# GpSimd waits for each step's five gathers to land before it issues the next five

## The chip, the cores and the metric

The kernel runs on one core of one Trainium2 chip. The metric is the time of one execution on the device in microseconds (us): the median of three timed runs is 8906.44 us for the kernel before.

The engines are named as in the profile: PE is TensorE's matmul, PEld its weight load, DVE is VectorE, ACT is ScalarE, POOL is GpSimd and SP is SyncE, which here only issues transfers. L605 is line 605 of the kernel before.

## The reference

A graph of 12,500 nodes (64 values each) and 400,000 edges (32 values each), sorted by target node. Layer 0 computes a message for each edge from its target, its source, its own values and a global vector, sums the messages over the target and updates the node; a layer norm follows. Two convolutions of layer 1 sum transformed rows of the source nodes over the target, each with a batch norm, and a last layer norm ends it.

```python
all_feat = jnp.concatenate([x[dst], x[src], edge_attr, u_per_node[dst]], axis=-1)
msg = jax.nn.relu(all_feat @ W1 + b1)
agg = jax.ops.segment_sum(msg, dst, num_segments=x.shape[0])
...
x = _layernorm(x + relu(concat(x, agg, u) @ W2 + b2))
...
msg = h[src] + edge_attr_emb_src                 # twice, h = x @ W + b
agg = jax.ops.segment_sum(msg, dst, num_segments=n_nodes) + h
```

The change touches the part `x[src] @ W1` of the first formula: the rows of the product are looked up by the source of each edge.

## The kernel before

The products of all nodes with the source half and the target half of W1 are made once and stored in HBM as `b_tab` (12,544 rows of 96 floats: 64 of the product, 32 zeros) and `a_tab`. Then comes the gather stage, pass 0 over the edges, which is what the change touches.

The edges are cut into 3125 tiles of 128, and five tiles (S = 5) form a step: 625 steps. A unit is two steps (k = 0 and 1), and 16 steps make a cycle. For each step

- POOL issues five indirect transfers (L605). Each takes 128 rows of 384 bytes from `b_tab`, by the indices in `index`, into one fifth of `rows[:, us, k]`. All five count on one semaphore, `rows_in[us][k]`, by 16 each.
- PE multiplies the edge values `eat` with the edge weights (L732, L733) into a PSUM bank.
- DVE waits for both and adds them in place (`add_step`, L1199).
- SP, once both steps of a unit are added, stores the unit to `q_tab` (L461) and loads the indices (L433) and edge values (L435) of the unit that is three units further on.

`rows`, `index` and `eat` have four slots of one unit each (us = 0 to 3). So the only things for which POOL waits, once for each unit, are the store of the unit that was in the slot four units before (`q_out`) and the arrival of the indices (`index_in`), both at L602 and L603.

Beside this stage the same engines build a dense matrix of edge counts, for layer 1. In cycles 1 to 37 DVE makes one-hot tiles before and after each add (`make_hot`, L1208, four instructions a step), PE multiplies them (L749, 32 matmuls a step), ACT copies the results (L978, eight copies a step), and SP stores what eight steps made, as two transfers of 3136 KB each (`store_pair`, L454, tensor `adj`), twice in a cycle: behind the add of the cycle's second and of its tenth step, with the q_tab store and the loads that stand there issued first.

Between the eighth and the ninth step POOL also issues 148 gathers of source indices (L617), on which the matrix's building waits. After the gather stage come sums over windows of edges (read back from `q_tab`), the node update, and the two convolutions, which read `adj` twice. These are not touched.

Every engine works through its own list in the order in which it is written; nothing reorders it. Semaphores alone tie the lists together.

Of the kernel before, what the change touches and what calls it, by code (L numbers as in the profile page):

```python
# [6 lines left out]
S = 5  # L7
# [39 lines left out]
def build(nc, a, out):  # L47
# [3 lines left out]
    with ctx:  # L51
# [3 lines left out]
        def sem(name):  # L55
            return ctx.enter_context(nc.semaphore(name))
# [206 lines left out]
        rows_in = [[sem(f"rows_in{u}_{k}") for k in range(2)] for u in range(4)]  # L263
# [303 lines left out]
        def _(pool):  # L567
# [28 lines left out]
            def gather_step(c, uu, k):  # L596
                us = uu % 4
                if k == 0:
                    use = c * 2 + uu // 4
                    if not (isinstance(use, int) and use == 0):  # L600
                        pool.wait_ge(q_out[us], use * 16)
                    pool.wait_ge(index_in[us], use * 16 + 16)  # L602
                    pool.nop(nofuse=True)  # L603
                for s in range(S):
                    nc.gpsimd.indirect_dma_start(  # L605
                        rows[:, us, k, S - 1 - s, :], None, b_tab[:, :],
                        bass.IndirectOffsetOnAxis(ap=index[:, us, 1 - k, s:s + 1], axis=0)).then_inc(rows_in[us][k], 16)

            for uu in range(CU):
                for k in range(2):  # L610
                    gather_step(0, uu, k)
                if uu == 3:
                    pool.wait_ge(src_out, 16)
                    pool.wait_ge(windows_known, 1)
                    pool.wait_ge(masks_made, 1)
                    for j in range(AB):
                        nc.gpsimd.indirect_dma_start(  # L617
                            win_lo[:, j, :], None, src_rows[:, :],
                            bass.IndirectOffsetOnAxis(ap=a_source[:, j:j + 1], axis=0)).then_inc(source_in, 16)
            with pool.Fori(1, CYCLES) as c:  # L620
                for uu in range(CU):
                    for k in range(2):
                        gather_step(c, uu, k)
            gather_step(CYCLES, 0, 0)

            for h in range(2):
# [878 lines left out]
```

## Time and profile before

| | before |
|---|---|
| median of 3 runs | 8906.44 us (8906.11 to 8907.19) |
| the profiled execution's own time | 8909.25 us |
| its span | 8907.4 us |
| POOL busy | 3992.7 us (45%) |
| DVE busy | 5129.2 us (58%) |
| PE busy | 5245.3 us (59%) |
| ACT busy | 2066.8 us (23%) |
| gathers of L605 | 3125, 955 ns mean, from 232.8 to 4356.0 us |
| transfers | 2113.78 MB, 237 GB/s over the span |

Busy time is a share of the whole span. The gather stage is the first half of it; POOL's share is high there and low behind it, and PE's is the reverse. Register, semaphore and issuing instructions don't count as busy, so that an engine which issues transfers back to back shows less than full.

### The profile page before, as it was taken

To read this page: it belongs to the slowest core of one execution; us is meant where nothing else is said; L and a number is where in the kernel's file an instruction comes from. 1 tells how busy PE (TensorE), PEld (TensorE's weight loads), DVE (VectorE), ACT (ScalarE), POOL (GpSimd) and SP (SyncE) were. 2 spreads that over 40 slices of the span, in tenths; PEclk is the share of its full clock that TensorE was granted. 3 is DMA by queue.
4 is the path that set the end of the run, shared out by engine and by line. 5 is a ranking of instruction groups with operands and counts; after the bars stand their busy time and mean duration, and the time that the engine had idled before them with its cause. 6 is when DMAs were issued, how large, how long until landed. Compare 5 with 4: busy or idle time off the path is not lost.

```text
span 8907.4 us, 146520 instructions
## 1 busy us (share of the span) xinstructions
PE 5245.3 (59%) x52767; PEld 4213.5 (47%) x52767; DVE 5129.2 (58%) x5849; ACT 2066.8 (23%) x5133; POOL 3992.7 (45%) x3983
## 2 busy tenths in 40 slices
PE   2146666666666666666200000121899999999997
PEld 2023333333333333333100000111899999999996
DVE  2147777777777777777499999999101112001113
ACT  0035555555555555555000000000000000000001
POOL 3777777777777777777522222444000110001111
PEclk7555555555555555555555555555999999999998
DMA  4136666676767666666644444433899999999996
GB/s 111 41 99 225 224 222 229 212 237 209 239 211 235 216 229 219 224 226 219 189 154 152 149 152 152 134 121 121 336 373 367 383 382 358 374 382 363 382 382 261
DMA packets 933510, 2113.78 MB, mean 237 GB/s; under 512 B 661392, under 2 KB 732646, under 8 KB 838462
## 3 DMA queue, kind: packets, MB, share of 16 engines
q1 hardware_dynamic: 774072, 1844.89, 55.4%
q0 software_dynamic: 137664, 259.86, 11.9%
q10 hardware_dynamic: 21696, 8.08, 0.6%
q8 instruction: 38, 0.62, 0.0%
q14 instruction: 40, 0.33, 0.0%
HBM read 1457.70 MB, written 654.73 MB: 237 GB/s over the span
## 4 chain that ended last, share of the span: by engine, by line
PE 34%; DVE 22%; issue 17%; DMA 15%; POOL 10%; SPq 1%; DVEq 1%; ACTq 0%; ACT 0%; POOLq 0%
PE psum L850 22%; DMA arena<-b_tab,arena 9%; POOL arena L605 7%; PE psum L732 5%; DVE edge_area L1208 4%; DVE arena L1245 4%; PE psum L749 4%; DVE arena L1250 4%; DMA arena<-adj 3%; DVE arena L1199 3%; DVE arena L1253 3%; DVE arena L1248 2%; PE psum L733 2%; POOL arena L617 2%; DMA arena<-in_src_steps 1%
## 5 line engine op out<-in xcount | busy, mean ns | idle before, releaser
L605 POOL DMA_INDIRECT arena<-b_tab,arena x3125 | 2984.3, 955 | 952.5 <-issue 942.1
L1208 DVE TENSOR_TENSOR edge_area<-psum,arena 128x1024 bf16<-128x1024 f32 x2368 | 2487.7, 1092 | 712.5 <-PE psum L749 712.5
L850 PE MATMUL psum<-arena 128*128 128x192 bf16 x29008 | 2447.8, 246 | 34.5 <-DMA arena<-adj 26.3
L850 PEld LDWEIGHTS psum<-arena 128*128 128x128 bf16 x29008 | 2401.9, 98 | 43.4 <-issue 40.1
L978 ACT CAST arena<-psum 128x392 bf16<-128x392 f32 x4736 | 1905.9, 495 | 1819.6 <-PE psum L749 1781.5
L749 PE MATMUL psum<-edge_area 64*128 64x98 bf16 x18944 | 1466.2, 271 | 595.9 <-ACT arena L978 582.1
L732 PE MATMUL psum<-w_edge,arena 96*128 96x288 f32 x1250 | 808.8, 750 | 1107.7 <-DVE arena L1199 1107.0
L749 PEld LDWEIGHTS psum<-edge_area 64*128 64x128 bf16 x18944 | 926.0, 123 | 919.3 <-issue 919.3
L669 POOL DMA_INDIRECT arena<-a_carry,a_carried x196 | 184.8, 943 | 2413.8 <-DVE arena L1369 1373.6
L1335 DVE TENSOR_REDUCE arena<-psum 128x64 f32<-128x192 f32 x296 | 104.2, 352 | 1698.5 <-PE psum L850 1113.0
L732 PEld LDWEIGHTS psum<-w_edge,arena 96*128 96x128 f32 x1250 | 312.1, 310 | 1230.6 <-issue 1230.4
L1253 DVE TENSOR_REDUCE arena<-arena 128x96 f32<-128x1536 f32 x294 | 800.6, 2723 | 31.0 <-DVE arena L1250 0.9
L631 POOL DMA_INDIRECT arena<-a_tab,m_target x196 | 282.0, 1439 | 902.8 <-DVE arena L1245 895.6
L733 PE MATMUL psum<-w_edge,arena 64*128 64x192 f32 x1250 | 626.2, 603 | 0.0
L1199 DVE TENSOR_TENSOR arena<-psum,arena 128x480 f32<-128x480 f32 x625 | 406.3, 650 | 362.9 <-DMA arena<-b_tab,arena 343.7
L733 PEld LDWEIGHTS psum<-w_edge,arena 64*128 64x128 f32 x1250 | 311.0, 308 | 471.3 <-issue 471.3
L1026 ACT COPY arena<-psum 98x256 f32<-98x256 f32 x98 | 36.5, 372 | 1623.8 <-PE psum L874 1623.8
L802 PE MATMUL psum<-ident,arena 96*128 96x96 f32 x196 | 44.1, 381 | 598.4 <-DVE arena L1261 598.4
L794 PE MATMUL psum<-ident,arena 128*96 128x128 f32 x196 | 75.2, 434 | 515.1 <-DVE arena L1253 515.1
L1245 DVE TENSOR_TENSOR arena<-arena 128x1024 f32<-128x1024 f32 x294 | 356.6, 1213 | 28.6 <-DMA arena<-q_tab 28.6
L1250 DVE SCALAR_TENSOR_TENSOR arena<-arena,mask_area 128x1024 f32<-128x1024 f32 x294 | 358.1, 1218 | 0.0
L999 ACT COPY arena<-psum 128x384 f32<-128x384 f32 x49 | 23.4, 478 | 1282.0 <-PE psum L802 1282.0
(240 smaller groups left out, 2274.8 us busy)
## 6 DMA issues: line engine op xcount, KB each, us to landing
arena<-adj SPq DMA_DIRECT2D x592, 1568.0 KB, 8.8
adj<-arena SPq DMA_DIRECT2D x148, 3136.0 KB
q_tab<-arena SPq DMA_DIRECT2D x312, 480.0 KB
arena<-q_tab SPq DMA_DIRECT2D x195, 768.0 KB, 6.0
arena<-in_edge_t_steps SPq DMA_DIRECT2D x312, 192.0 KB
arena<-b_tab,arena POOLq DMA_INDIRECT x3125
arena<-m_cont SPq DMA_DIRECT2D x49, 192.0 KB, 2.8
m_carry<-arena SPq DMA_DIRECT2D x49, 192.0 KB, 3.2
```

Source lines behind the costliest of these rows:

```text
L605: nc.gpsimd.indirect_dma_start(rows[:, us, k, S - 1 - s, :], None, b_tab[:, :], bass.IndirectOffsetOnAxis(ap=index[:, us, 1 - k, s:s + 1], ...
L631: nc.gpsimd.indirect_dma_start(a_w[:, b % 4, :], None, a_tab[:, :], bass.IndirectOffsetOnAxis(ap=m_target[:, b:b + 1], axis=0)).then_inc(a ...
L732: mm(psum[:, half, 2 * W0:5 * W0], eat[:, us, 1 - k, 0, :], w_edge[:, :], start=True, stop=True)
L733: mm(psum[:, half, 0:2 * W0], eat[0:2 * C, us, 1 - k, 1, :], w_edge[0:2 * C, W0:3 * W0], start=True, stop=True)\
L749: one = mm(psum[:, bank + h, e * NB:(e + 1) * NB], hot_lo[at, d, b * BATCH + e, :], hot_hi[at, d, b * BATCH + e, :], start=True, stop=True)
L850: one = mm(psum[:, h, 0:3 * F], ring[:, r, n, :], xs[l][:, k, :], start=(k == 0 and not own), stop=(k == NB - 1))
L978: copy(stage[:, h2, h, :, column:column + BATCH], psum[:, 2 + 2 * b + h, 0:BATCH * NB].rearrange("p (e n) -> p n e", n=NB)).then_inc(kept, 1)
L1199: V.tensor_tensor(of, psum[:, k, 0:S * W0], of, ALU.add).then_inc(added, 1)
L1208: one = V.tensor_tensor(to[:, d, :, :], over(lanes, [P, HOT, n], 1), over(code, [P, HOT, n], 2), ALU.is_equal)
L1245: V.tensor_tensor(it, it, over(target, [P, WM, F], 1), ALU.add).then_inc(targeted, 1)
L1250: V.scalar_tensor_tensor(it, it, 0.0, over(mask, [P, WM, F], 2), ALU.max, ALU.mult).then_inc(relued, 1)
L1253: V.tensor_reduce(to, win[:, u, :, :].rearrange("p i f -> p f i"), AX.X, ALU.add).then_inc(summed, 1)
```

## The change

Behind the five gathers of a step POOL now waits until they have landed, 16 × 5 counts more on that step's semaphore, and an empty instruction that may not be merged with its neighbours follows the wait. It is done for all 625 steps. The semaphore and the value are those for which DVE waits ahead of its add of the same step.

```diff
@@ -605,6 +605,8 @@
                     nc.gpsimd.indirect_dma_start(
                         rows[:, us, k, S - 1 - s, :], None, b_tab[:, :],
                         bass.IndirectOffsetOnAxis(ap=index[:, us, 1 - k, s:s + 1], axis=0)).then_inc(rows_in[us][k], 16)
+                pool.wait_ge(rows_in[us][k], (c * 2 + uu // 4) * (16 * S) + 16 * S)
+                pool.nop(nofuse=True)
```

No other engine's list changes. On POOL, the steps from the ninth on (in the first cycle, behind the 148 gathers) stand so before; `q_out1` and `index_in1` are the semaphores of slot 1:

```order
L605 DMA arena<-b_tab,arena 128x96 [waits q_out0,index_in0]
L605 DMA arena<-b_tab,arena 128x96 x9
L605 DMA arena<-b_tab,arena 128x96 [waits q_out1,index_in1]
L605 DMA arena<-b_tab,arena 128x96 x9
L605 DMA arena<-b_tab,arena 128x96 [waits q_out2,index_in2]
```

and so now, where `rows_in0_1` is the semaphore of slot 0, second step:

```order
L605 DMA arena<-b_tab,arena 128x96 [waits q_out0,index_in0]
L605 DMA arena<-b_tab,arena 128x96 x4
L605 DMA arena<-b_tab,arena 128x96 [waits rows_in0_0]
L605 DMA arena<-b_tab,arena 128x96 x4
L605 DMA arena<-b_tab,arena 128x96 [waits rows_in0_1,q_out1,index_in1]
L605 DMA arena<-b_tab,arena 128x96 x4
L605 DMA arena<-b_tab,arena 128x96 [waits rows_in1_0]
```

The gathers stand in the same order; a row of ten without a wait has become two rows of five, each behind a wait. The other place is where the eighth step ends and the 148 gathers begin, before:

```order
L605 DMA arena<-b_tab,arena 128x96 x9
L605 DMA arena<-b_tab,arena 128x96 [waits index_in3]
L605 DMA arena<-b_tab,arena 128x96 x9
L617 DMA arena<-src_rows,a_source 128x64 [waits masks_made,windows_known,src_out]
L617 DMA arena<-src_rows,a_source 128x64 x147
```

and now (two lines were added, so L617 reads L619):

```order
L605 DMA arena<-b_tab,arena 128x96 x4
L605 DMA arena<-b_tab,arena 128x96 [waits rows_in3_0]
L605 DMA arena<-b_tab,arena 128x96 x4
L619 DMA arena<-src_rows,a_source 128x64 [waits rows_in3_1,masks_made,windows_known,src_out]
L619 DMA arena<-src_rows,a_source 128x64 x147
```

The 148 gathers now also stand behind the landing of the eighth step; among themselves they have no wait.

## Rows read from the trace of the kernel before

**Rows 1.** Windows by stage: busy us (count) per engine, clock, DMA share, GB/s.
```profile
1000.00:2000.00 1000.00, 625.82 (x5771) 387.57 (x5773) 753.32 (x802) 516.41 (x1284) 755.89 (x802) 0.50 0.69 224
5000.00:6000.00 1000.00, 138.31 (x480) 94.69 (x481) 969.80 (x786) 21.75 (x41) 322.61 (x221) 0.50 0.42 142
```
**Rows 2.** Line L605: durations, first and last start, idle before, who waited.
```profile
L605 POOL DMA_INDIRECT arena<-b_tab,arena x3125: 940/944/7356, 232.8 to 4356.0; - x196
  issue: 942.1, 3091
  DMA arena<-in_src_steps: 10.4, 34
  DVE arena L1199: 343.7, 127
```
**Rows 3.** Timeline of DVE, 1923 to 1951 us: start, us, what, idle before.
```profile
1924.19 0.65 DVE L1199 TENSOR_TENSOR arena<-psum,arena 128x480 f32<-128x480 f32 x1
1930.05 0.65 DVE L1199 TENSOR_TENSOR arena<-psum,arena 128x480 f32<-128x480 f32 x1
1936.34 0.66 DVE L1199 TENSOR_TENSOR arena<-psum,arena 128x480 f32<-128x480 f32 x1 [0.35 <-DMA arena<-b_tab,arena]
1945.70 0.66 DVE L1199 TENSOR_TENSOR arena<-psum,arena 128x480 f32<-128x480 f32 x1 [3.41 <-DMA arena<-b_tab,arena]
```
**Rows 4.** Timeline of POOL and DVE, 264 to 281 us.
```profile
271.28 0.94 POOL L605 DMA_INDIRECT arena<-b_tab,arena  x1 [0.30 <-issue]
277.52 0.95 POOL L605 DMA_INDIRECT arena<-b_tab,arena  x1 [0.30 <-issue]
...
273.87 0.66 DVE L1199 TENSOR_TENSOR arena<-psum,arena 128x480 f32<-128x480 f32 x1 [3.60 <-DMA arena<-b_tab,arena]
280.35 0.66 DVE L1199 TENSOR_TENSOR arena<-psum,arena 128x480 f32<-128x480 f32 x1 [5.83 <-DMA arena<-b_tab,arena]
```
**Rows 5.** Chain that ended last, at the stage's end: start, us, what.
```profile
4355.66 0.30 issue
4355.97 2.61 DMA arena<-b_tab,arena
4358.63 0.04 issue
4358.67 0.67 DVE arena L1199
```
**Rows 6.** Timeline, 4399 to 4402 us: a wait of POOL for DVE.
```profile
4399.02 1.21 DVE L1245 TENSOR_TENSOR arena<-arena 128x1024 f32<-128x1024 f32 x1
4400.51 1.15 POOL L631 DMA_INDIRECT arena<-a_tab,m_target  x1 [4.54 <-DVE arena L1245]
```
**Rows 7.** The chain again: queue instructions of SP between an add and its store.
```profile
1924.86 0.05 SPq L461
1924.91 0.04 issue
1924.95 0.03 SPq L461
1924.98 0.03 issue
1925.01 0.40 SPq L461
```
**Rows 8.** Timeline of SP and POOL around a store of adj.
```profile
1927.62 0.85 SPq L454 DMA_DIRECT2D adj<-arena  x2
...
1927.99 0.94 POOL L605 DMA_INDIRECT arena<-b_tab,arena  x1 [0.31 <-issue]
...
1934.23 0.94 POOL L605 DMA_INDIRECT arena<-b_tab,arena  x1 [0.30 <-issue]
```
**Rows 9.** Windows of 4 us around the same store, columns as in rows 1.
```profile
1920.00:1924.00 4.00, 2.99 (x35) 1.92 (x34) 2.83 (x4) 2.27 (x6) 3.03 (x4) 0.50 0.17 37
...
1928.00:1932.00 4.00, 2.18 (x18) 1.15 (x18) 3.97 (x5) 2.81 (x8) 3.09 (x4) 0.50 1.04 356
1932.00:1936.00 4.00, 2.75 (x35) 1.92 (x34) 2.81 (x3) 2.55 (x7) 3.09 (x4) 0.50 1.00 427
...
1944.00:1948.00 4.00, 1.49 (x5) 0.77 (x6) 2.30 (x3) 0.00 (x0) 2.87 (x4) 0.50 0.92 299
```
**Rows 10.** DMA issues: count, KB each.
```profile
adj<-arena SPq DMA_DIRECT2D x148, 3136.0 KB
```

## The prediction

> **What bounds the kernel now.** I read the windows by stage first. In the gather stage POOL has the largest busy share, though DVE's is nearly the same, and none is full: 755.89 of 1000 us against DVE's 753.32, PE's 625.82, ACT's 516.41 and a DMA share of 0.69; behind the stage, from 5000 to 6000 us, DVE alone is nearly full at 969.80 and POOL at 322.61, so a gather stage that ends later moves that part but doesn't stretch it [rows 1]. Busy shares don't decide it. What does is the line of the gathers: of 3125, 3091 had idle time put down to "issue", 942.1 us, which is 0.305 us each, and the 34 put down to the index load had 10.4 us, 0.306 us each [rows 2]. A real wait would be longer than the gap that every gather has anyway. So POOL never waited for an index or a slot: it issues one gather each 0.944 + 0.305 = 1.249 us, from 232.8 to 4356.0 us. A step is 5 × 1.249 = 6.24 us, and 625 steps make 3903 of those 4123 us; the 148 other gathers between them (some 185 us at the same pace) and a few gathers slowed to as much as 7.4 us are the rest.
>
> Then I asked how near the others are. DVE does two adds 1924.19 and 1930.05, 5.86 us apart, when it waits for nothing of POOL's [rows 3]. The loop of DVE, PE and ACT would thus run at 5.9 us a step. It waited for gathers 127 times, 343.7 us in all [rows 2], just the difference that keeps it at POOL's pace. So POOL sets the stage, with 0.35 us a step in hand for the others, and its time between two steps is on the path in full.
>
> **What the change adds.** No gather is added. Each step gets the time from the end of the fifth gather's instruction to its landing. The gathers of a step overlap one another as before, so it is one landing a step, not five. The terms:
>
> 1. Landing with the DMA queues quiet. Three rows show it, each where DVE stood idle for that gather. The fifth gather of a step starts at 271.28 and ends at 272.22; the add starts at 273.87 [rows 4]. DVE starts 0.09 us after a landing (at the stage's end the landing is 4355.97 + 2.61 = 4358.58, the add 4358.67 [rows 5]), so the landing is at 273.78, 1.56 us after the end. The next: 277.52 + 0.95 = 278.47, landing 280.26, 1.79 us. The last of the stage: 4355.97 + 0.94 = 4356.91, landing 4358.58, 1.67 us. The middle one of the three is a step behind which a unit's store and loads fall, as will be the case every second step. I take 1.70 us.
>
> 2. The restart. POOL's first gather after a landing starts how much later than the usual gap? Where POOL waited for DVE, the instruction ended at 4400.23 and POOL's started at 4400.51, 0.28 us later [rows 6], the usual gap of 0.30. But the trace has no wait here with empty instructions and register work behind it. Ahead of a first step of a unit stand now, one after another and no longer under a running gather, the new wait, the empty one, a register operation, the old wait and again an empty one; ahead of a second step the wait and an empty one. Two queue instructions of SP with their gaps take 0.15 us [rows 7]. Bounds: nothing (or 0.02 less, by rows 6) and 0.4 us; I take 0.15 as the mean of both kinds of step.
>
> So a step becomes 6.24 + 1.70 + 0.15 = 8.09 us where nothing is stored, and 1.85 × 625 = 1156 us are added.
>
> The Trainium skill ("DMA: Bandwidth & Descriptors", section on the anatomy of one DMA on the SWDGE path) gives an indirect transfer from GpSimd about 2.0 us fixed, plus bytes over 436 GB/s, mostly for the confirmation of the write. For 48 KB this is an estimate of 2.1 us, against the 1.6 to 1.8 us behind the instruction, or 2.6 from its start, which rows 4 and 5 show. By it this first term would be 2.1 × 625 = 1313 us instead of 1063; where the page begins its count isn't said, and the measured landing is used.
>
> 3. Landing while the matrix is stored. There are 148 / 2 = 74 stores of two transfers of 3136 KB [rows 10]. Around one, the DMA share goes from 0.17 to 1.04 with 356 to 427 GB/s, for some 17 us [rows 9]; 6.42 MB at 425 GB/s are 15.1 us. The fifth gather that started with it, 1927.99 to 1928.93, landed at 1936.34 − 0.09 = 1936.25, 7.3 us after its end; that of the next step, 1934.23 to 1935.17, at 1945.61, 10.4 us after [rows 3, 8]. Between these two landings five gathers came in, in 9.36 us: 1.87 us each while a store runs, against 1.249 at which POOL offers them. So part of 10.4 is a queue of gathers which POOL can no longer build, as it has never more than five under way.
>
> What stays: the store is issued 1927.62 − 1924.19 = 3.4 us after the start of an add [rows 3, 8]. With the wait, that add follows its landing by 0.09 us, so the first packets come about 4.4 us after a landing, in the fourth gather of the next step (it runs 4.05 to 4.99). As the gather beside the store did, it lands 7.3 us after its end, at 12.3; the fifth 1.87 later, at 14.2. That is 7.9 us after its own end at 6.24, 6.2 more than 1.70. The store ends near 21 us. The next step's gathers go out from 14.6 to 20.8; those that are held come in at once when it ends, the fifth near 22.3, 1.5 us late, less what was counted. The sum is 7.0 us for each store (6.2 and 0.8), 74 × 7.0 = 518 us. From below: only the three gathers at the slow rate, 4 us or so. From above: three steps as deep as the trace has them (the second rival).
>
> What hides the rest: DVE, PE and ACT need 5.9 of now 8.1 us, so their work lies under POOL's. They wait longer, at no cost. DVE's 343.7 us of waits grow and change nothing. Slots and indices: with POOL at most one step ahead of the add, the store for which it waits was begun six steps before, and the indices were loaded four steps before, some 32 us; an index load held 8 us by a store is still in time. The 148 gathers begin eight steps later in waits (15 us, counted), and the steps of the window sums, the node update and the convolutions have the same work behind a later start. The trace shows no idle time of POOL in which a landing could be hidden.
>
> **The sum**, for the profiled execution of 8909.25 us: 8909.25 + 1156 + 518 = 10,583 us. The median of the runs lies 2.8 us under that execution; I forecast 10,580 us, +18.8%.
>
> **The rivals.**
> - *The store costs nothing more.* Gathers, when only five are out and the store has the engines for the rest, might be taken in turn and land as when quiet. Then 8909 + 1156 − 3 = 10,062 us. Against it: the gather beside the store's first packets had little of its own kind ahead of it, since the gathers of the quiet time land within 1.8 us and one is issued each 1.249, and took 7.3 us. The Trainium skill (the same page, section "SWDGE vs HWDGE vs iDMA") says that each DMA engine takes GpSimd's and the other queues in turn, which would speak for this rival if a turn were short; rows 3 and 8 show turns that cost a gather 1.87 us each.
> - *The landings stay as long as they are now.* If each step's first gather meets the same hole at the store anew, three steps a store wait some 7.3, 10.4 and 7 us: 5.6 + 8.7 + 5.3 = 19.6 above quiet, 74 × 19.6 = 1450, 8909 + 1156 + 1450 − 3 = 11,512 us. For it: a gather after a pause stands again behind what the store has queued. Against it: the 10.4 was with gathers of two steps waiting, and the store has only 15 us.
> - *Not slower: POOL gets back in the issue what it waits.* If the 0.944 us of a gather's instruction were time lost to gathers still under way, then after a wait they would be shorter. It decides at 1.85 / 5 = 0.37 us less for each; from there on the loop of 5.9 us would set the pace, and the time would be 8906 or down to 8906 − 625 × 0.35 = 8690 us. Against it: the shortest of 3125 took 0.940 us, the median 0.944 [rows 2]; there are no fast ones even at the start, where nothing was under way. That the wait is met at once, and so does nothing, would end at 8906 too, but it asks for the very count that DVE's add waits for.
>
> **How the numbers follow.** The forecast has 0.84, the store for nothing 0.06, the landings as now 0.08, not slower 0.02. The forecast's own range: the quiet landing with restart 1.65 to 2.05 us, that is 1031 to 1281; a store 4 to 11 us, that is 296 to 814. Together 10,233 to 11,001 us. I give 10,230 to 11,010; the rivals lie outside, with 0.16 in all, and the forecast's edges a little more. About 0.2% can be told from no change: slower 0.98, within 0.01, faster 0.01.
>
> **What would show it.** In the profile after: the gathers still 0.944 us; every fifth one followed by an idle time put down to DMA from `b_tab`, near 2.15 us (1.70, the usual gap of 0.30 and 0.15) in quiet steps and 8 to 9 in the step a store begins in; the stage's end near 6030 us instead of 4357; DVE idle before the add of every step; DMA share near 0.5 instead of 0.69; the work behind the stage as long as before, 4548 us. It would be wrong if the quiet waits were not near 2 us, if two or three steps a store had long waits, or if gathers became shorter after a wait.

## The result and the profile after

The changed kernel takes 10,687.7 us (median of 8 runs, 10,682.2 to 10,691.7) against 8907.4 us (8906.1 to 8911.2). The ratio is 1.1998, 95% interval 1.1985 to 1.2011. I had forecast 10,580 us, in a range of 10,230 to 11,010: the way and the size were right, and 108 of the 1780 us were missing.

The line of the gathers and what waits for them, from the page of the changed kernel (the columns are the line, the count, busy us and mean ns, then the idle time just before and what ended most of it). All line numbers behind L606 have grown by two:

```profile
span 10689.0 us, 147221 instructions
...
L605 POOL DMA_INDIRECT arena<-b_tab,arena x3125 | 2980.2, 954 | 2736.3 <-DMA arena<-b_tab,arena 1857.5
L1210 DVE TENSOR_TENSOR edge_area<-psum,arena 128x1024 bf16<-128x1024 f32 x2368 | 2487.7, 1092 | 712.3 <-PE psum L751 712.3
L980 ACT CAST arena<-psum 128x392 bf16<-128x392 f32 x4736 | 1905.8, 495 | 3532.5 <-PE psum L751 3532.5
L1201 DVE TENSOR_TENSOR arena<-psum,arena 128x480 f32<-128x480 f32 x625 | 411.0, 658 | 2098.3 <-DMA arena<-b_tab,arena 2084.9
```

POOL's busy time on the gathers is what it was (2980.2 us, 954 ns mean). Its idle time before them is 2736.3 us. Before it was 942.1 + 10.4 = 952.5 [rows 2]. The difference, 1783.8 us, is the whole change: the span grew by 10,689.0 − 8907.4 = 1781.6 us. DVE's wait for the gathers went from 343.7 to 2084.9 us; that is the other side of the same time and adds nothing of its own.

One view shows that the loss is inside the gather stage alone. Its columns are those of [rows 1]. These are the 4544 us that stand behind the stage, to the end of the span, in the changed kernel:

```profile
6145.00:10689.00 4544.00, 2775.86 (x30898) 2673.39 (x30898) 2211.68 (x2734) 118.79 (x326) 770.27 (x592) 0.78 0.73 272
```

and these are the last 4544 us of the kernel before:

```profile
4363.00:8907.00 4544.00, 2775.35 (x30898) 2672.79 (x30898) 2211.81 (x2734) 118.78 (x326) 768.87 (x591) 0.78 0.73 272
```

The counts agree to one instruction, the busy times to 1.4 us, the granted clock is 0.78 in both: the later parts only begin later. In the stage a window of 1000 us now reads so, against 755.89 us of POOL, 753.32 of DVE and a DMA share of 0.69 in [rows 1]:

```profile
1000.00:2000.00 1000.00, 428.77 (x3959) 265.72 (x3958) 523.59 (x548) 354.13 (x880) 517.71 (x549) 0.50 0.47 150
```

Every engine's busy share fell by the same third. That is the sign of one wait that all share, not of an engine that became slower.

**One wait, taken apart.** The chain that ended last, in order of time, through two quiet steps of the changed kernel (start, us, what):

```profile
2054.00 2.56 DMA arena<-b_tab,arena
2056.55 0.02 issue
2056.58 0.02 POOLq L609
2056.59 0.70 issue
2057.30 0.94 POOL arena L605
...
2062.29 2.48 DMA arena<-b_tab,arena
2064.76 0.02 issue
2064.78 0.02 POOLq L609
2064.80 0.04 issue
2064.85 0.04 POOLq L603
2064.89 0.70 issue
2065.59 0.94 POOL arena L605
```

The fifth gather starts at 2054.00 and ends at 2054.94; its landing is at 2056.56, 1.62 us behind the end. In the next step the two are 2063.23 and 2064.77, 1.54 us. Then POOL's wait is seen as met (L609, the second time also the old wait of L603), and from there 0.70 us go by with nothing that the profile names, before the gather starts. The restart is 0.74 us in one step and 0.82 in the other, where the forecast had 0.45 (0.30 of the usual gap and 0.15).

**A cycle.** The timeline of POOL has these starts of a step in a cycle and the idle time ahead of each; between them stand four gathers each with 0.30:

```profile
2006.61 0.94 POOL L605 DMA_INDIRECT arena<-b_tab,arena  x1 [8.44 <-DMA arena<-b_tab,arena]
...
2015.35 0.94 POOL L605 DMA_INDIRECT arena<-b_tab,arena  x1 [2.81 <-DMA arena<-b_tab,arena]
...
2023.56 0.94 POOL L605 DMA_INDIRECT arena<-b_tab,arena  x1 [2.28 <-DMA arena<-b_tab,arena]
...
2049.01 0.94 POOL L605 DMA_INDIRECT arena<-b_tab,arena  x1 [2.89 <-issue]
...
2065.59 0.94 POOL L605 DMA_INDIRECT arena<-b_tab,arena  x1 [2.36 <-DMA arena<-b_tab,arena]
...
2079.88 0.94 POOL L605 DMA_INDIRECT arena<-b_tab,arena  x1 [8.35 <-DMA arena<-b_tab,arena]
...
2088.73 0.94 POOL L605 DMA_INDIRECT arena<-b_tab,arena  x1 [2.91 <-DMA arena<-b_tab,arena]
```

The store that belongs to 8.35 is in SP's timeline:

```profile
2068.30 0.85 SPq L454 DMA_DIRECT2D adj<-arena  x2
```

Of the cycle's 16 idle times, twelve are quiet (mean 2.41 us, one of them the 2.89 where the loop turns, with its branch and register work behind the landing). Four belong to stores: 8.44 + 2.81 + 8.35 + 2.91 = 22.51, less 4 × 2.41, is 12.9 for two stores, 6.4 us each. Each store has one long wait and one slightly long one, as forecast, not three. The whole stage bears this out. POOL's waits for its own gathers are

```profile
  POOL arena L605: 1973.7, 623
```

and in the timeline 74 of the 623, one for each store, are over 8 us (mean 8.47); the other 549 have a mean of 2.45. The mean landing of the quiet ones in the chain, from 760 us on, is 1.61 us behind the fifth gather's end.

### The profile page after: what moved, and what is told of

Same layout as the page of the kernel before. It is cut to its first block, busy times and chain, and to the rows that moved or that the text cites. A ratio compares the mean times of both kernels' runs of the same rounds, so it can differ in the third digit from the quotient of the medians.

```text
span 10689.0 us, 147221 instructions
## 1 busy us (share of the span) xinstructions
PE 5246.3 (49%) x52767; PEld 4214.9 (39%) x52767; DVE 5173.8 (48%) x5849; ACT 2065.9 (19%) x5133; POOL 3989.7 (37%) x3983
## 4 chain that ended last, share of the span: by engine, by line
POOL 24%; DMA 24%; PE 20%; issue 19%; DVE 12%; SPq 1%; POOLq 0%; ACTq 0%; ACT 0%; DVEq 0%
POOL arena L605 22%; DMA arena<-b_tab,arena 19%; PE psum L852 19%; DVE arena L1247 3%; DVE arena L1252 3%; DMA arena<-adj 3%; DVE arena L1255 2%; DVE arena L1250 2%; POOL arena L619 1%; POOL arena L589 1%; DMA arena<-m_carry,m_carried 0%; PE psum L884 0%; DVE arena L1353 0%; DMA arena<-q_tab 0%; SPq L533 0%
## 5 line engine op out<-in xcount | busy, mean ns | idle before, releaser
L605 POOL DMA_INDIRECT arena<-b_tab,arena x3125 | 2980.2, 954 | 2736.3 <-DMA arena<-b_tab,arena 1857.5
L1201 DVE TENSOR_TENSOR arena<-psum,arena 128x480 f32<-128x480 f32 x625 | 411.0, 658 | 2098.3 <-DMA arena<-b_tab,arena 2084.9
L644 POOL DMA_INDIRECT arena<-q_tab,m_window x98 | 154.0, 1571 | 360.7 <-DVE arena L1255 353.6
```

The source lines that it names most:

```text
L605: nc.gpsimd.indirect_dma_start(rows[:, us, k, S - 1 - s, :], None, b_tab[:, :], bass.IndirectOffsetOnAxis(ap=index[:, us, 1 - k, s:s + 1], ...
L1201: V.tensor_tensor(of, psum[:, k, 0:S * W0], of, ALU.add).then_inc(added, 1)
```

## The experiments

All start from the kernel before or the changed one, and time each against the kernel before on the same chip (8906.6 us for the first four, 8910.0 us for the others).

**1 and 2. Quarter stores.** How much of the loss is the stores', and does it go by their bytes? The same edit is made in both kernels. They leave out three quarters of the matrix and read one quarter back in place of all four, so that their layer 1 is wrong; the number of stores and the bytes that the convolutions read stay.

```diff
-                    sp.dma_start(adj[of][some(q, 1), :, :] ..., stage[:, h, of, :, :] ...)
+                    to, width = (slice(0, QH * P), QH) if of == 0 else (slice(0, P), 1)
+                    sp.dma_start(adj[of][some(q, 1), :, to] ..., stage[:, h, of, 0:width, :] ...)
-                                     adj[r // 2][some(i, 1), :, r % 2 * QH * P:(r % 2 + 1) * QH * P]
+                                     adj[0][some(i, 1), :, 0:QH * P]
```

Expected of the kernel before with it:

> The kernel before, but of each store of the matrix only a quarter is written (1568 KB instead of 6272 KB; the second convolution input is read from that quarter, so the layer 1 result is not the reference's). It is the baseline of the run with the wait and the quarter store. If POOL's issue alone sets the gather stage, as read from the trace, nothing changes: 8,880 to 8,910 us, and the gathers keep their 1.249 us pace. If the stores delayed the stage before, it is 8,600 to 8,800 us.

Measured: 8910.5 us, ratio 1.0005 (0.9995 to 1.0014). The stores never delayed the kernel before. POOL's line has the same 952.5 us of idle time as with the full stores:

```profile
L606 POOL DMA_INDIRECT arena<-b_tab,arena x3125 | 2984.1, 955 | 952.5 <-issue 951.0
```

So the long landings fell into the slack of the others.

Expected of the changed kernel with it:

> The changed kernel with the same quarter stores. The theory splits the added 1781 us into about 1290 us for quiet landings and restarts (625 x 2.05 us) and about 490 us for the stores (74 x 6.6 us), the second part growing with the bytes. With a quarter of the bytes it should be 74 x 1.5 to 3 us, 110 to 220 us: 10,300 to 10,420 us. Rival: a gather beside a store meets a fixed hole whatever the bytes: 10,650 to 10,700 us.

Measured: 10,400.0 us, ratio 1.1678 (1.1659 to 1.1698). The wait now costs 10,400.0 − 8910.5 = 1489 us instead of 1780, so three quarters of the bytes were worth 291 us, 3.9 us a store, inside what was expected. The timeline of POOL in this kernel shows a step that a store begins in, and the next ones:

```profile
2053.87 0.94 POOL L606 DMA_INDIRECT arena<-b_tab,arena  x1 [2.45 <-DMA arena<-b_tab,arena]
...
2064.90 0.94 POOL L606 DMA_INDIRECT arena<-b_tab,arena  x1 [5.10 <-DMA arena<-b_tab,arena]
...
2073.17 0.94 POOL L606 DMA_INDIRECT arena<-b_tab,arena  x1 [2.33 <-DMA arena<-b_tab,arena]
```

A store still costs 5.10 less some 2.35, 2.7 us. A line through 6.4 us at 6272 KB and 2.7 at 1568 would leave 1.5 us at no bytes; two sizes don't show whether that is a real remainder. The rival, a hole that is as long whatever the bytes, is refuted.

**3. Half as many waits.**

```diff
-                pool.wait_ge(rows_in[us][k], ...)
-                pool.nop(nofuse=True)
+                if k == 1:
+                    pool.wait_ge(rows_in[us][k], ...)
+                    pool.nop(nofuse=True)
```

> The wait stands only behind the second step of each unit, 312 waits instead of 625, with ten gathers between two. Theory (one landing and one restart for each wait, stores on top): 312 x 2.08 = 650 us, and a store costs about 8 us, since ten gathers queue behind it instead of five, 590 us: 10,150 us. Rival: everything goes by the number of waits, the stores too: 8907 + 1781 / 2 = 9,797 us.

Measured: 10,192.0 us, ratio 1.1441 (1.1422 to 1.1460): 1285 us above before, not half of 1780, and 42 us above the sum expected. The quiet waits are as long as in the changed kernel, but those at a store are longer:

```profile
2022.46 0.94 POOL L605 DMA_INDIRECT arena<-b_tab,arena  x1 [2.34 <-DMA arena<-b_tab,arena]
...
2074.83 0.94 POOL L605 DMA_INDIRECT arena<-b_tab,arena  x1 [10.63 <-DMA arena<-b_tab,arena]
```

Now ten gathers stand between two waits, and more of them go out beside the store. SP issues its two transfers from 2054.78 on, 0.85 us for both, and the next gather starts just behind them:

```profile
2054.78 0.85 SPq L454 DMA_DIRECT2D adj<-arena  x2
...
2055.77 0.94 POOL L605 DMA_INDIRECT arena<-b_tab,arena  x1 [0.30 <-issue]
```

This gather is the fourth of the ten, so seven are behind the store. In the changed kernel it is two: the store is issued from 2068.30 to 2069.15, and the step's last gathers start at 2069.34 and 2070.59. That costs 10.63 − 2.34 = 8.3 us a store, 74 × 8.3 = 614. The quiet part is then 1285 − 614 = 671, 2.15 us for each of 312 waits. This is what was left over, but the timeline gives it by itself too: the 237 waits of this kernel that are not a store's have a mean of 2.48 us, 2.18 above the usual gap. One landing and one restart for each wait, and a store's cost apart from them: the sum holds at another count.

**4. The wait one step late.** POOL waits for the landing of the step before, with five gathers always still going out.

```diff
-                pool.wait_ge(rows_in[us][k], (c * 2 + uu // 4) * (16 * S) + 16 * S)
+                if k == 1:      # the unit's first step
+                    pool.wait_ge(rows_in[us][0], (c * 2 + uu // 4) * (16 * S) + 16 * S)
+                elif uu > 0:    # the second step of the unit before
+                    pool.wait_ge(rows_in[(uu - 1) % 4][1], (c * 2 + (uu - 1) // 4) * (16 * S) + 16 * S)
+                elif ...:       # behind the first cycle
+                    pool.wait_ge(rows_in[3][1], c * (32 * S))
                 pool.nop(nofuse=True)
```

> POOL waits, behind the gathers of a step, for the landing of the step before it, so five gathers are always still going out. Theory: a quiet landing (1.55 us) is far inside the 6.24 us of the next step, so quiet waits cost nothing, and only a store's long landings reach through, 3 to 4 us a store, 220 to 300 us: 9,130 to 9,210 us. Rival: what costs is that the instruction queue of POOL can't run ahead any more, 0.45 us at each wait: 625 x 0.45 = 280 us more, 9,410 to 9,490 us.

Measured: 9125.5 us, ratio 1.0245 (1.0228 to 1.0262), 219 us above before instead of 1780, and 5 us under the range expected. The line of the gathers, its idle time by what ended it:

```profile
  issue: 867.3, 2825
  DMA arena<-b_tab,arena: 302.5, 300
```

300 times the wait is named, 302.5 us in all, most of them with the 0.30 that every gather has; the rest is in some of the size of this one:

```profile
2066.72 0.94 POOL L605 DMA_INDIRECT arena<-b_tab,arena  x1 [3.19 <-DMA arena<-b_tab,arena]
```

3.19 − 0.30 = 2.9 us, about once a store. In the whole stage 77 idle times of POOL are over 1.5 us, and they hold 210 us beyond the usual gap, nearly all of the 219; there are 74 stores. Quiet waits cost nothing here. So neither the wait as such nor a POOL queue that can't run far ahead is dear; what is dear is that POOL has nothing to do until the landing.

**5. A wait that is met already.**

```diff
-                pool.wait_ge(rows_in[us][k], (c * 2 + uu // 4) * (16 * S) + 16 * S)
-                pool.nop(nofuse=True)
+                if not (isinstance(c, int) and c == 0 and uu < 4):
+                    pool.wait_ge(rows_in[us][k], (c * 2 + uu // 4) * (16 * S))
+                    pool.nop(nofuse=True)
```

> The wait and the empty instruction stand where they do in the changed kernel, but the count waited for is that of eight steps before, long reached. It shows what the instructions cost when POOL doesn't stand. Theory: they are worked off under running gathers, 8,907 us within 10. Rival: the empty instruction costs time of its own on POOL, 0.1 to 0.4 us a step: 8,970 to 9,160 us.

Measured: 8908.5 us, ratio 0.9999 (0.9989 to 1.0009). The instructions, in 617 of the 625 steps, cost nothing that can be seen as long as gathers run over them.

**6. One more empty instruction.**

```diff
                 pool.nop(nofuse=True)
+                pool.nop(nofuse=True)
```

> The changed kernel with a second empty instruction behind the first. The restart after a landing takes 0.74 to 0.83 us in the trace of the changed kernel, against 0.28 us of the one wait that stood inside a gather's own instruction. Theory: the 0.45 us are the start of a gather from a standstill, behind a wait of its own; a second empty instruction adds 0.02 to 0.06 us, 10,700 to 10,730 us. Rival: the empty instruction is the price, 0.3 to 0.45 us each: 10,880 to 10,970 us.

Measured: 10,695.5 us, ratio 1.2005 (1.1985 to 1.2025), no different from the changed kernel's 1.1998. The chain has the same 0.70 with two of them:

```profile
2056.95 0.02 POOLq L609
2056.96 0.70 issue
2057.66 0.94 POOL arena L605
```

A second empty instruction adds nothing, not even the 0.02 to 0.06 us that I expected of it. That the first one is as cheap is likely but not shown: without it the wait is merged into the gather, which is the next run.

**7. The wait inside the gather's instruction.** Without the empty instruction, in the first 16 steps, the wait is merged into the next gather where nothing else stands between.

```diff
-                pool.nop(nofuse=True)
+                if not isinstance(c, int):
+                    pool.nop(nofuse=True)
```

> The changed kernel, but in the first 16 steps and behind the last one there is no empty instruction behind the new wait, so that the wait becomes part of the next gather's instruction in the steps that have no index wait between. One look, at the idle time ahead of those gathers. Theory: landing 1.55 us and restart 0.28 us, an idle time of 1.85 us instead of 2.3 us ahead of the second step of each unit of the first cycle; the total 4 us less. Rival: the restart is 0.74 us wherever the wait stands, an idle time of 2.3 us.

The chain of this kernel, two steps one behind the other, the first with the wait merged, the second with the index wait (L603) standing by itself:

```profile
285.01 2.55 DMA arena<-b_tab,arena
287.56 0.26 issue
287.82 0.94 POOL arena L605
...
292.81 2.50 DMA arena<-b_tab,arena
295.31 0.02 issue
295.33 0.04 POOLq L603
295.38 0.70 issue
296.08 0.94 POOL arena L605
```

The gather starts 0.26 us behind the landing against 0.77. The timeline has seven merged waits, with idle times of 1.76 to 1.87 us, where the changed kernel has 2.24 to 2.32 in the same steps. The total was measured once, and 4 us can't be told from one run; the verdict rests on these rows. So the 0.70 us belong to a gather that begins from a standstill behind a wait that stands by itself, with its empty instruction. Why it takes that long stays open: the profile names nothing in this time. The merged form has not been run over the whole stage, where the counts come from registers.

## Why the prediction came out as it did

**That POOL sets the stage, and its time between steps is on the path in full: right.** The idle time added on POOL, 1783.8 us, is the time added to the span within 2 us. Reading the 0.305 and 0.306 us gaps as no waits at all [rows 2] decided it. The chain in the page before would have misled, as it gives POOL 10% of the span:

```profile
PE 34%; DVE 22%; issue 17%; DMA 15%; POOL 10%; SPq 1%; DVEq 1%; ACTq 0%; ACT 0%; POOLq 0%
```

**One landing a step, not five: right.** Run 3 counts it the other way: with half the waits the quiet part is half (671 us of some 1,310).

**Landing, 1.70 us: a little high.** The rows above have 1.62 and 1.54. Of the three values that I averaged, 1.79 was the highest, 3 us behind the issue of a unit's store. In the changed kernel such a store, issued at 2065.69, is over near 2069.0 by the page's 3.3 us to landing, ahead of the fifth gather at 2070.59; that this is the reason has not been tested. At 1.6 this is 0.1 × 625 = some 60 us too much.

**Restart, 0.15 us over the usual gap: the term that was mis-sized.** It is 2.41 − 1.60 = 0.81 us from landing to gather on the mean of the quiet steps, 0.5 over the usual gap and 0.36 over my value: 625 × 0.36 = 225 us too little. I priced the added instructions, which cost nothing that can be seen (runs 5 and 6), and took the start itself from the one wait that the trace had, POOL's for DVE [rows 6]. That wait was part of the gather's instruction, and run 7 shows that in this form the restart is 0.26 us; a wait with its own instruction has 0.70 behind it. Even my upper bound, 0.4, was below the real 0.5.

**A store, 7.0 us: nearly right.** 6.4 measured, 74 × 0.6 = 44 us too much. The step that I worked out landed 7.9 us behind the fifth gather's end; the trace has 8.35 − 0.8 = 7.6. The 0.8 us of the step after it was badly derived: gathers that go out until 20.8 and land at 22.3 are 1.5 us behind, which is no longer than a quiet landing, so the working gives nothing for it. The rows have 2.81 and 2.91 there, 0.4 to 0.5 us above a quiet wait. Run 2 shows that it grows with the bytes and run 3 that it grows with the gathers queued behind it.

The three errors give −60 + 225 − 44 = 121 us, and 108 were missing; they partly cancel, which helped the total, and the rest is in the rounding of means of one cycle. The other signs came out near what was written: gathers of 0.944 us in the median, 2.41 us of idle time where 2.15 was expected, a DMA share of 0.47, the last gather at 6137 us where the stage was to end near 6030, and 4544 us behind it.

**The rivals.** That a store costs nothing more would have given 10,062 us; runs 1 and 2 show 291 us for three quarters of the bytes. That landings stay as long as they were is refuted by the rows of the cycle: one long wait a store, not three. That gathers become shorter after a wait is refuted too: 954 ns mean after, 955 before. The Trainium skill ("DMA: Bandwidth & Descriptors", the section on the anatomy of one DMA) gives about 2.0 us fixed for a transfer from GpSimd. By the rows here a gather takes 2.5 to 2.6 us from the start of its instruction, or 1.5 to 1.6 from its end, so the skill's figure fits neither beginning. The same section of the Trainium skill has about 50 ns for the dispatch by the sequencer. Behind a wait of its own the runs show 0.70 us until the gather starts.

**What hid the rest: right.** DVE, PE and ACT had no loss of their own, nor had the later stages. One small thing was missed and stays unexplained: ahead of the fourth step of the stage POOL was idle for 5.68 us, of which 2.94 are "issue" behind a wait that had been met.

## What to carry to other kernels

When an engine issues small transfers back to back and sets the pace, a wait for its own last landing costs the landing plus the restart, once for each wait, and in this kernel nothing hid it; here 2.1 us beyond the usual gap at each of 625 waits, 6.4 us more where a large store ran beside it. If a limit on transfers in flight is needed, wait for the group before the last one: nearly as many waits then cost 219 us instead of 1780, and only where landings were longer than a group's issue. Price a wait by a row in which that engine really stood, with the wait in the same form; a gap under running work says nothing of it.

## What I had not expected of the hardware

A gather that starts from a standstill begins 0.74 to 0.82 us behind the landing when the wait stands by itself, and 0.26 us behind it when the wait is part of the gather's own instruction (run 7); a second empty instruction between adds nothing that can be seen (run 6). While a store of 6272 KB runs, a gather's landing goes from 1.6 to 7.6 us behind its instruction, and with a quarter of the bytes to some 4.3 (5.10 less 0.8).
